# A hyena layer with adapters: the products of the last stage in another order on TensorE

### What is the reference?

```
x = x + hyena(layernorm(x))        # ends in: (gate * conv) @ out_w + out_b
y = x
z = (y - mean(y)) / sqrt(var(y) + 1e-5)
out = y + z @ (sum_k weights[k] * W[ids[k]]).T + sum_k weights[k] * b[ids[k]]
```

### What was edited?

The order of the lists changes on three engines, and some lags with it. On PE the turn of `z` goes to the head of the round with a lag of four rounds in place of three, the projection goes ahead of the turn of `o`, and the adapter product goes to the end of the round. ScalarE and VectorE get lists to match; `finish`, the last addition, has a lag of five. No function and no buffer changes.

```diff
-                pipelined(act, B, T, [(z_high, 3), (o_high, 1), (norm, 2), (store, 6)])
+                pipelined(act, B, T, [(z_high, 4), (norm, 3), (o_high, 1), (store, 6)])
...
-                pipelined(pe, B, T, [(conv, 1), (adapt, 4), (turn_z, 3), (turn_o, 1), (project, 2)])
+                pipelined(pe, B, T, [(turn_z, 4), (conv, 1), (project, 2), (turn_o, 1), (adapt, 4)])
...
-                pipelined(dve, B, T, [(bias_x, 0), (gate, 1), (finish, 4), (z_low, 3), (o_low, 1), (residual, 2)])
+                pipelined(dve, B, T, [(finish, 5), (z_low, 4), (bias_x, 0), (gate, 1), (residual, 2), (o_low, 1)])
```

### What did one profiled run look like?

The page is one execution under the profiler, slowest core; times in us unless marked ns, Lnnn a source line. Parts: engine busy times, 40 slices in busy tenths (PEclk is TensorE's granted clock), DMA queues, the critical chain, the costliest instruction groups (busy, mean ns, idle before and its releaser), DMA issues. The chain is left out here.

```text
span 2644.2 us, 39549 instructions
## 1 busy us (share of the span) xinstructions
PE 2415.0 (91%) x12804; PEld 1564.5 (59%) x12804; DVE 1463.2 (55%) x2188; ACT 850.0 (32%) x1151; POOL 969.1 (37%) x1189
## 2 busy tenths in 40 slices
PE   6689999999999999699999779989999999999998
PEld 2267777777777776243343356666666666666665
DVE  6634434444443433477776556666666666666665
ACT  3333443343343343244444312222222222222221
POOL 2322222222222222000000056666666666666664
PEclk9789999999999999799999889999999999999999
DMA  5543554544454453899999866555555555555553
GB/s 183 200 124 128 193 165 143 177 145 163 148 173 163 158 164 137 312 343 341 340 344 344 303 190 203 152 155 149 153 151 150 156 149 149 158 150 148 158 151 101
DMA packets 207925, 496.59 MB, mean 188 GB/s; under 512 B 18411, under 2 KB 18732, under 8 KB 190836
## 3 DMA queue, kind: packets, MB, share of 16 engines
q1 hardware_dynamic: 153588, 395.09, 47.2%
q10 hardware_dynamic: 54272, 100.68, 10.2%
HBM read 276.27 MB, written 219.43 MB: 187 GB/s over the span
## 5 line engine op out<-in xcount | busy, mean ns | idle before, releaser
L1034 DVE TENSOR_TENSOR m_m<-m_psA,m_spec 128x1024 f32<-128x1024 f32 x256 | 295.5, 1217 | 149.8 <-PE m_psA L939 128.8
L1194 ACT ACTIVATE b_z<-b_y,b_shift,b_rstd 128x512 f32<-128x512 f32 x128 | 104.2, 814 | 760.0 <-POOL b_shift L1161 760.0
L701 POOL TENSOR_TENSOR vl<-v,vh 128x512 fp32r<-128x512 f32 x128 | 165.6, 1294 | 432.5 <-ACT vh L661 432.5
L956 PE MATMUL m_psW<-m_m,mats 64*64 64x512 f32 x2048 | 249.1, 593 | 0.0
L939 PE MATMUL m_psA<-m_xin,mats 64*64 64x512 f32 x1536 | 203.9, 605 | 42.9 <-DMA m_xin<-spec 32.5
L180 PE MATMUL b_psF<-wfh,b_zh 128*128 128x512 f32 x512 | 215.9, 422 | 1.4 <-DVE b_zl L1297 1.4
L180 PE MATMUL psV<-wvh,nth 128*128 128x512 f32 x512 | 215.7, 421 | 0.0
L180 PE MATMUL b_psO<-woh,b_oh 128*128 128x512 f32 x512 | 212.1, 414 | 0.0
L180 PE MATMUL psG<-wgh,nth 128*128 128x512 f32 x512 | 204.2, 399 | 0.0
L1156 POOL TENSOR_TENSOR b_rstd<-b_mv,b_eps 128x1 f32<-128x1 f32 x128 | 66.9, 523 | 374.6 <-DVE b_mv L1293 374.6
L182 PE MATMUL b_psF<-wfh,b_zl 128*128 128x512 f32 x512 | 203.1, 397 | 0.0
(11 more groups left out here) (122 smaller groups left out, 4602.9 us busy)
## 6 DMA issues: line engine op xcount, KB each, us to landing
m_xin<-spec SPq DMA_DIRECT2D x31, 2304.0 KB, 14.6
spec<-fs1o SPq DMA_DIRECT2D x32, 2048.0 KB, 6.8
spec<-m_wo ACTq DMA_DIRECT2D x64, 1024.0 KB, 10.3
b_fin<-spec SPq DMA_DIRECT2D x128, 512.0 KB, 4.0
xg<-in_L_attn_x_dram SPq DMA_DIRECT2D x64, 512.0 KB, 6.5
gate_d<-gto SPq DMA_DIRECT2D x32, 1024.0 KB, 3.9
b_gin<-gate_d SPq DMA_DIRECT2D x128, 256.0 KB, 3.9
b_xin<-in_L_attn_x_dram SPq DMA_DIRECT2D x256, 128.0 KB, 3.9
```

The costliest lines, as they stand in the source:

```text
L701: pool.tensor_tensor(vl[:, t % 2], v[:, t % 2], vh[:, t % 2].bitcast(F32), ALU.subtract).then_inc(v_lo, 1)
L956: mm = pe.matmul(psW[pair % 2][half[slot], q, :], ws[slot][half[q]], m[half[q], pair % RM, part, slot, :], start=part == 0, stop=part == 1)
L1034: dve.tensor_tensor(m[:, (k - 2) % RM, part], psA[k % RA][:], spec[:, par, part], ALU.mult).then_inc(m_done, 1)
L1194: act.activation(z[:, t % 2], y[:, t % 2], ACT.Identity, bias=shift[:, t % 2:t % 2 + 1], scale=rstd[:, t % 2:t % 2 + 1]).then_inc(z_done, 1)
```

### How long did it take before?

| | before |
|---|---|
| time, median of 3 runs | 2643.75 us (2641.79 to 2646.72) |
| the profiled execution | 2646.0 us, its span 2644.2 us |
| mean granted clock of TensorE | 0.978 of full speed |
| PE busy | 2415.0 us (91%) |
| VectorE (DVE) busy | 1463.2 us (55%) |
| GpSimd (POOL) busy | 969.1 us (37%) |
| ScalarE (ACT) busy | 850.0 us (32%) |

### What was predicted before the run?

PE was taken to bound the last stage, waiting about 0.9 us in each 8.58 us round. Removing that wait gives 7.7 us; 128 rounds save 111 us, so 2644 - 111 = 2533 us, between 2518 and 2562 us.

### What happened to the run time?

Faster: a run takes 3.2% less time than it did.

| | before | after |
|---|---|---|
| time, median | 2645.23 us (2641.79 to 2647.9, 4 runs) | 2560.57 us (2556.93 to 2563.14, 4 runs) |
| ratio | | 0.968, 95% interval 0.9662 to 0.9698 |
| span of the profiled execution | 2644.2 us | 2561.2 us |
| VectorE busy | 1463.2 us | 1525.2 us |
| GpSimd busy | 969.1 us | 916.4 us |

What follows compares the result with a forecast made beforehand.

Steps and rivals of the forecast that it cites:

- The turn of z waits 0.9 us a round, and this wait goes: PE, last stage: about 0.9 us of an 8.58 us round is waiting at z's turn; a further round removes it.
- The adapter product finds z's low part ready in the same round: PE's adapter product, behind transform and projection: z's low part ends 2.02 us after the turn starts, well before it.
- The gate is ready 4.1 to 4.2 us after the head of the round and TensorE comes for it at 4.35 us: VectorE to PE: o ready after 2.02 + 3 x 0.7 us, just before PE turns it at about 4.35 us.
- A round of 7.7 us: Last stage: a round takes 8.58 - 0.9 = 7.7 us once the wait at z's turn is gone.
- the forecast gain of 111 us: Last stage: 128 rounds save 0.87 us each, 111 us; fill and drain change by a few us.
- 2533 us, between 2518 and 2562 us: Whole kernel: forecast time 2644 - 111 = 2533 us and its range; chances 0.94 faster, 0.03 the same, 0.03 slower.
- The strongest way to end slower, a gate that comes late: Gate on VectorE: o over 1.1 us later than counted would give about 2655 us; chance of slower 0.03.
- Its second half, data that lands late: Second reason given for a late o: data of the additions now ahead of it on VectorE land late.

### Why the prediction held, and where it was off

The main cause of the gain is that the chain from the end of a tile's projection through its sum, statistics, scalars and normalisation to the turn of z got a further round. With the lags alone raised and every order left as before, the kernel took 2539.3 us against 2649.1 us. The new lists as they stand brought nothing on top: the changed kernel took 2560.6 us, some 21 us more. That loss is not TensorE's new order but the place of one VectorE operation: with the bias addition moved behind the gate, and the other lists as changed, the kernel took 2525.2 us. This is also 14 us less than with the lags alone, but hardly any of it comes from the rounds: from the fifth transform of the stage to the last, the profiles have 950.5 us with the new lists so mended and 951.3 us with the lags alone. Of the 19 us between the two profiled spans, 15 lie before the fifth transform and 3 behind the last, and no run tells what makes them.

- *The turn of z waits 0.9 us a round, and this wait goes.* Right. The wait before the turn, 0.76 us a round by the profile, is gone, and nowhere in the new profile does TensorE wait for the normalised tile.
- *The adapter product finds z's low part ready in the same round.* Right: in a round whose turn of z starts at 2206.18, z's low part ends at 2208.14, while the adapter product begins only after the turn of `o` at 2210.73.
- *The gate is ready 4.1 to 4.2 us after the head of the round and TensorE comes for it at 4.35 us.* This is the step that failed. Each of the bias addition and the gate's product was counted at 0.7 us, as measured in the old place. In the new place both run beside GpSimd's corrections and take 0.97 us. The gate was ready 4.49 us after the head in one round of 7.83 us; TensorE, counted by the starts of its matmuls, would have come for it at 4.41 us or so, close to the forecast, and came at 4.55 us. The weight load for the turn of `o` waited 0.49 us a round, of which some 0.2 us cost time.
- *A round of 7.7 us.* It measured 7.94 us, and 0.24 us by 128 rounds is 31 us. The mean round before was 8.64 us and not the 8.58 us of the one that was read, which gives 8 us back: the forecast gain of 111 us came out at 85 us. With GpSimd's corrections cut to one column of 512 the round was 7.68 us and the time 2526.8 us; with the bias addition only moved behind the gate it was 7.74 us and 2525.2 us. So TensorE's own need was 7.7 us, as forecast, and the gate kept the changed kernel from it.
- *2533 us, between 2518 and 2562 us.* The measured 2560.6 us lies 1.4 us below the upper end. The direction and the mechanism of the gain were right; that the time still fell inside the range, with one step wrong by 0.2 us a round, was in part luck.
- *The strongest way to end slower, a gate that comes late.* It was the right place to look, and part of it happened, but at 0.2 us a round and not the 1.1 us that would have used up the gain. Its second half, data that lands late, was seen too. The load of x into its buffer is issued only after that of the gate's data, which waits for the gate. From 1525 to 2560 us the bias addition waited 17 times for x, 17.8 us in all, against 3 times and 2.2 us before, and 13 rounds behind the fourth took 8.7 to 9.2 us, nine of them among the first 34 and four among the last 11. In the kernel with the bias addition behind the gate it waited once; with the corrections cut it waited 16 times, 13.8 us in all, and the time was 2526.8 us all the same, so such waits alone need not cost much. An estimate for the changed kernel, from the starts of its transforms: 79 rounds in the middle, with one such wait, are 7.90 us each, the 28 before them 8.17 us and the 16 behind them 8.13 us, together 11 us more.

The mechanism that makes the two operations slow is shown from both sides. VectorE's operations with both inputs in SBUF stand while one of GpSimd's additions or products on a whole tile in SBUF runs: the bias addition began at 2208.06 beside a correction that ended at 2208.43, and ended 0.55 us behind it, after 0.92 us; with the bias addition moved, the gate's product began 0.04 us behind a correction of 1.29 us and took 1.80 us. GpSimd's operations stand for VectorE's in turn: before, a scalar operation on one column took 0.53 us beside the bias addition, and 0.19 us once that was moved away. VectorE's operations that read PSUM kept to 0.7 us throughout. The Trainium skill, "SBUF — State Buffer", section "Who interferes with whom", states that a VectorE instruction with two SBUF inputs contends with a GpSimd instruction that reads SBUF, and that issue order decides who blocks. The traces agree with both, with the 1.80 us of a product behind a correction, and the 0.63 us of a one-column scalar behind an addition.

So the change moved this contention too. Before, GpSimd's short scalar operations lost to VectorE and lengthened the chain to z; with the bias addition alone moved late in the old kernel, 57 us of its time went. After, VectorE loses to GpSimd's long corrections and lengthens the way to `o`. But the further round did not need the scalars to be faster: with the lags alone raised, the first of them still took 0.53 us and the wait of TensorE was gone.

### What carries over to other kernels?

When TensorE waits for a chain through other engines once a round, raise the lag of what ends the chain first and measure that before changing the order of the lists; a new order moves every other engine's work too, and here it cost 21 us until one operation was moved back out of the way. Before counting an operation at its old duration in a new place, lay GpSimd's timeline beside it: with both inputs in SBUF it can take 0.97 or 1.8 us in place of 0.7 us. Put such operations behind the one that the critical path needs, where their wait costs nothing.

### What did the hardware show?

- The contention appears in the records as longer busy time and not as idle time before the instruction. VectorE's busy time rose from 1463.2 to 1525.2 us with the same 2188 instructions; of the kernel with the bias addition behind the gate, the product and the bias addition have means of 1.71 and 1.77 us, and it is the fastest of those that do all the work.
- Not every GpSimd operation holds VectorE for its whole recorded span. In the old kernel with its bias addition moved late, the power on one column ran from 2473.00 to 2473.55, and the gate's product, started at 2473.16, still took 0.69 us; beside a correction with 0.37 us left to run, in the changed kernel, an addition of the same size took 0.92 us. The Trainium skill, "SBUF — State Buffer", section "Who interferes with whom", has the second instruction block until the first is done; for this operation the measurement does not bear that out, as far as the rough spans of GpSimd can tell.
- In the kernel with the lags alone raised, nearly all rounds took 7.64 us by starts of the transform, but 11 rounds behind the fourth took 8.4 to 8.9 us, five of them 16 rounds apart, once per sequence. It is the same contention: in each of the 11 the gate's product started behind GpSimd's addition that writes `yb` (L1178) and took 1.03 to 1.65 us. In the round of 8.82 us from 1930.64 VectorE idled for 0.33 us ahead of the bias addition, with no wait that the profile shows, and GpSimd's scalars went first; the addition that writes `yb` began at 1934.17, the product at 1934.38, and it took 1.61 us; TensorE then waited 0.98 us for `o`.
